# Moving chunk 6's value matmuls behind image 0's transform, and the means and variances around chunk 7's

**Profiler page.** How to read it: one execution, slowest core, us unless ns; L and a number is a source line. 1 busy time by engine, 2 the same in 40 slices (tenths; PEclk the granted TensorE clock), 3 DMA queues, 4 the chain that set the end, 5 groups by cost and what they waited for, 6 DMA issues and landing times. The chain is left out here.

```text
span 691.6 us, 14427 instructions; the slowest of 8 cores (679.5 to 691.6 us)
## 1 busy us (share of the span) xinstructions
PE 592.4 (86%) x5824; PEld 214.7 (31%) x5824; DVE 477.3 (69%) x785; ACT 334.9 (48%) x570; POOL 441.9 (64%) x307
## 2 busy tenths in 40 slices
PE   0599999995999987989999997999888887978863
PEld 0233333332222223323423422343222332333311
DVE  2789999743011112866778774989798989899993
ACT  0133223232677756666576674667633444444431
POOL 0677788844000000688889876996978778878892
PEclk9999999997999998999999998999999999999987
DMA  8989998863433460198867667765679877978874
GB/s 253 332 191 251 259 265 205 188 139 62 122 97 87 119 155 2 19 190 159 162 151 145 144 153 154 133 120 96 100 145 150 155 128 148 157 124 153 152 134 78
DMA packets 115201, 103.28 MB, mean 149 GB/s; under 512 B 71360, under 2 KB 104640, under 8 KB 113088
## 3 DMA queue, kind: packets, MB, share of 16 engines
q1 hardware_dynamic: 106064, 69.34, 38.9%
q0 software_dynamic: 9072, 33.03, 31.5%
HBM read 52.55 MB, written 66.58 MB: 172 GB/s over the span
## 5 line engine op out<-in xcount | busy, mean ns | idle before, releaser
L1362 POOL TENSOR_TENSOR sum_p<-sum_p,prod_p 128x1024 f32<-128x1024 f32 x115 | 294.3, 2559 | 30.1 <-DVE prod_p L1394 23.0
L1394 DVE TENSOR_TENSOR prod_p<-ps,val 128x1024 f32<-128x1024 f32 x115 | 135.7, 1216 | 42.8 <-POOL sum_p L1362 36.3
L1394 DVE TENSOR_TENSOR prod_d<-ps,val 128x1024 f32<-128x1024 f32 x102 | 118.3, 1214 | 17.3 <-ACT ps L1219 15.5
L989 PE MATMUL ps<-prod_d,base 64*64 64x512 f32 x816 | 103.7, 626 | 23.7 <-DVE prod_d L1394 13.2
L354 PE MATMUL ps<-x_in,bands 64*64 64x512 f32 x1024 | 118.8, 600 | 0.1
L931 PE MATMUL ps<-xh,wh 128*32 128x512 f32 x768 | 88.8, 595 | 4.4 <-ACT t L1135 1.2
L316 ACT ACTIVATE x_out<-ps,norm_b 128x512 f32<-128x512 f32 x64 | 40.5, 684 | 81.9 <-PE ps L354 81.8
L1381 DVE BATCH_NORM_STATS2 six_t<-t 128x6 f32<-128x512 f32 x32 | 19.7, 680 | 85.5 <-ACT t L1135 85.5
L958 PE MATMUL ps<-xm,base 128*32 128x256 f32 (+1 forms) x1024 | 72.1, 419 | 4.1 <-ACT acc L1207 1.1
L972 PE MATMUL ps<-t,w 128*32 128x256 f32 x1152 | 69.8, 390 | 1.5 <-ACT t L1224 1.5
L921 PE MATMUL ps<-xr,base 128*32 128x512 f32 x512 | 62.9, 626 | 6.8 <-DMA xr<-x 5.9
(11 more groups left out here) (77 smaller groups left out, 641.0 us busy)
## 6 DMA issues: line engine op xcount, KB each, us to landing
x_in<-x SPq DMA_DIRECT2D x16, 1072.0 KB, 9.1
x<-x_out SPq DMA_DIRECT2D x32, 512.0 KB, 6.9
xr<-x SPq DMA_DIRECT2D x64, 256.0 KB, 5.1
out<-x SPq DMA_DIRECT2D x128, 128.0 KB, 5.1
out<-acc POOLq DMA_DIRECT2D x32, 512.0 KB, 6.4
out<-sum_p POOLq DMA_DIRECT2D x31, 512.0 KB, 6.0
w_src<-wsrc SPq DMA_DIRECT2D x1, 384.0 KB, 24.7
w<-w2t SPq DMA_DIRECT2D x1, 288.0 KB, 24.4
```

The lines of the kernel that those rows point to most:

```text
L989: mm = nc.tensor.matmul(ps[H2 * side:H2 * side + H2, sums[a], :], same[rows, rows], d_slot(g, tap)[rows, a * HALF:(a + 1) * HALF], start=( ...
L1362: nc.gpsimd.tensor_tensor(total, total, prod_p[:, k % P_RING, :], ALU.add).then_inc(p_added, 1)
L1394: return nc.vector.tensor_tensor(dst.rearrange("p (m r w) -> p m r w", m=count, w=W), taps_of(tap).rearrange("p (m r w) -> p m r w", m=1, ...
```

**Starting point.**

| what | value |
| --- | --- |
| median of 3 runs | 694.52 us (693.97 to 695.46) |
| profiled execution | 693.43 us |
| its span, slowest core (core 0) | 691.6 us |
| spans of the other cores | 690.7 (core 7), 687.5 (core 1), 679.5 to 683.0 (the rest) |
| TensorE busy | 592.4 us (86%) |
| VectorE busy | 477.3 us (69%) |
| GpSimd busy | 441.9 us (64%) |
| ScalarE busy | 334.9 us (48%) |
| mean granted clock, core 0 | 0.961 |

**Task.**

```python
def reference(x, L0_conv_kernel, w_v, w1, gn_gamma, gn_beta, w2, b2):   # x: 16 x 512 x 64 x 64, f32
    x = x + _L0_conv_ref(_gn(x), L0_conv_kernel)        # layer 0: group norm, 4x4 blur, residual
    return x + _L1_conv_ref(_gn(x), w_v, w1, gn_gamma, gn_beta, w2, b2)

def _L1_conv_ref(x, w_v, w1, gn_gamma, gn_beta, w2, b2):
    t = relu(group_norm(d4_1x1(x, w1), gn_gamma, gn_beta, cmid))   # d4_1x1: 1x1 conv over a group of 8
    wgt = einsum('oi,bighw->boghw', w2, t) + b2         # 9 taps per position, per group element
    ...                                                 # the taps are turned for each group element
    xv = d4_1x1(x, w_v)                                 # "values"
    pats = unfold_patches(xv, 3)
    return (wv * pats).sum(axis=4)                      # 9 products of a tap and a shifted value, summed
```

**Patch.** One constant, `HELD_V = 2`, holds back `block_v` of chunks 6 and 7 of image 0, where before only chunk 7's was held back. Chunk 6's is now done behind the last inverse, where chunk 7's was. Chunk 7's is done between the means and the variances, on TensorE and on ScalarE. ScalarE evicts the variances ahead of the two copies of the edges, where before it evicted them behind. The wide ring now reaches up to the variances, so the means no longer wait for all evictions before them.

```diff
+HELD_V = 2
@@ order_at_first
         for c in range(CHUNKS):
-            if c < CHUNKS - 1:
+            if c < CHUNKS - HELD_V:
                 yield ("block_v", c, 1), QM
...
+        yield ("block_v", CHUNKS - 2, 1), QM
+        yield ("means", 0), 1
         yield ("block_v", CHUNKS - 1, 1), QM
-        yield ("means", 0), 1
         yield ("variances", 0), 1
@@
-    WIDE_MM = AT_FIRST["means", 0] - 1
+    WIDE_MM = AT_FIRST["variances", 0] - 1
@@ TensorE
-            if c < CHUNKS - 1:
+            if c < CHUNKS - HELD_V:
                 block_v(0, c)
...
-        block_v(0, CHUNKS - 1)
+        block_v(0, CHUNKS - 2)
 
         pe.wait_ge(setup, SETUP)
         pe.wait_ge(weights.w2_built, 1)
         means(0)
+        block_v(0, CHUNKS - 1)
         variances(0)
@@ ScalarE
-            if c < CHUNKS - 1:
+            if c < CHUNKS - HELD_V:
                 keep_block_v(0, c)
...
-        keep_block_v(0, CHUNKS - 1)
+        keep_block_v(0, CHUNKS - 2)
 
         act.wait_ge(setup, SETUP)
         keep_means(0)
+        keep_block_v(0, CHUNKS - 1)
+        keep_variances(0)
         edges(0)
-        keep_variances(0)
```

**Effect.** New time over old: 1.0127, so slower.

The changed kernel took 699.55 us (median of 7 runs, 695.22 to 701.37) beside 695.46 us for the kernel before in the same comparison (7 runs, 687.16 to 697.77): slower, by less than 2%. The ratio is 1.0127, with a 95% interval of 1.0078 to 1.0175. The ratios here leave out executions in which a die was disturbed or that took over 1.5% longer than the fastest of their kernel; the medians do not.

What follows compares the result with a forecast made beforehand. One chain was taken as the bound: the last chunk's load, its matmuls, norm statistics, edges, first values. Values(0) 3.2 us later, with a possible 1.7 us from the clock mostly left out, gave 698.0 us, range 695.4 to 700.2.

Steps and rivals of the forecast that it cites:

- The 3.4 us taken out become idle time, and the forward stays.: TensorE ahead of chunk 7's forward: taking out chunk 6's values only lengthens the DMA wait; the forward still starts at 245.22.
- the way to the other side: At chunk 7's forward: load lands as the shortened block ends, forward 5.4 us earlier, total 2.2 us less, 692.3; faster 0.07.
- Values(0), the first matmuls that need the copied edges, were to start 3.2 us later: Behind chunk 7's values: variances, then edges, come later, so values(0) start at about 266.3 instead of 263.07, 3.2 us later.
- the clock's term: At chunk 7's forward on core 0: a longer idle stretch can add 1.7 us, as on core 7 (5.34 against 3.64).
- Everything after it shifts with it.: From values(0) to the end: all later work moves by the same 3.2 us, as no slack was seen to absorb it.

**Why the prediction was right in its direction and too low.**

It put the time at 698.0 us, 3.5 us above the kernel before. The measured medians lie 4.1 us apart, and the ratio stands for 8.8 us (5.4 to 12.2 us; 1.27% and its bounds, of 694.52 us).

**What was the main cause.** The 16 matmuls of chunk 6's values, 3.4 us with their evictions, left a place where TensorE waited anyway, ahead of chunk 7's forward (the first matmuls that need the load of image 0's last chunk). They came to lie on the chain that leads from this forward to the first product of a tap and a value on VectorE. From the forward's start to that product, the kernel before took 28.0 us in the mean of its cores. The two kernels that have chunk 7's values between means and variances, and one wait filled with useless matmuls, took 31.4 us: that is the longer chain, +3.4 us. The changed kernel took 32.5 and, when repeated, 32.3 us: another 1 us is lost because the clock falls in the longer wait.

**"The 3.4 us taken out become idle time, and the forward stays."** In the mean of the cores this nearly held: the idle time ahead of the forward grew from 1.28 to 3.91 us, and the forward started 0.8 us earlier. The forward that releases the load, chunk 6's, did not move (its end is at 236.2 us in the mean of both kernels). But the time from there to chunk 7's forward scatters: 7.0 to 9.6 us over the cores before, where the block of matmuls alone filled 7.0 us, and 5.9 to 9.7 us after. On two cores of the changed kernel the load had landed by 5.9 us, earlier than the old block would have let the forward start; that is part of the way to the other side that the prediction named (a load that lands as the shortened block ends), and it gave these cores 1.1 us. With the 16 matmuls left out altogether the kernel took 692.68 us beside 694.68 us, with a ratio whose interval (0.9950 to 1.0031) holds no change.

**Values(0), the first matmuls that need the copied edges, were to start 3.2 us later, as the variances now come behind chunk 7's values.** This held. Means to variances went from 1.89 to 4.73 us (+2.84), variances to values(0) from 1.47 to 2.17 (+0.70), and the means came 0.24 us earlier behind the forward: 3.30 us. It did not matter for the chain which of the two places the work took: with both chunks' values ahead of the means, and the old order behind them, the forward's end to the means grew by 3.43 us instead.

**The step that failed is the size of the clock's term.** The prediction named it as something that "can bring this 1.7 us" to the forward and left most of it out of its sum, which has 0.3 us above 694.5 and 3.2. It came on seven of eight cores: there the forward took 4.95 to 6.52 us, against 3.62 to 3.64 on all cores but one before. The mean rose from 3.85 to 5.41 us, +1.56. On the slowest core of the profiled run it took 6.14 us, at a granted clock of 0.58, after 5.91 us of idle time: +2.50. When 16 useless matmuls filled that wait, the forward was back at 3.63 us, and the way from its start to the first product became 1.06 us shorter; the rest was given back as the steps from values(0) to the first product took 0.72 us longer. The Trainium skill, "TensorE: Matmul & The Clock Gate", section "HAM oscillation — how this bites in real kernels", tells of a DMA wait after which the next group of matmuls starts at the lower clock. These traces agree on seven of the eight cores, as with 6.14 us against 3.64 for the same matmuls.

**"Everything after it shifts with it."** In the means of the two profiled executions the first product came 3.7 us later (272.64 to 276.35) and the spans of the cores were 4.8 us longer (684.4 to 689.2). That the first product's shift lies so near to the forecast is in part luck: the clock added 1.2 us between the forward and the first product, and the forward started 0.8 us earlier. On the slowest cores, which are core 0 before and core 4 after, the first product moved from 272.85 to 280.15 us, and the span from 691.6 to 698.8 us. 1.24 us of these 7.30 are a forward that started later (246.46 instead of 245.22), and 6.06 us are its own and the following steps: forward +2.50, means -0.24, variances +2.84, values(0) +0.70, values(0) to taps -1.28, first tap to first product +1.54. The last two are the clock again: with chunk 7's values ahead of it, values(0) ran faster (2.79 us instead of 5.34, granted 0.98 instead of 0.58), and the taps behind the next wait ran slower (granted 0.83 instead of 1.00). But two different cores are compared here, and what makes a core the slowest lies in large part behind the first product: from there to the end these two took 418.7 us each, while the cores of all the kernels took 406 to 421 us. Core 4 of the kernel before had its first product at 274.91 us, later than core 0, and ended 8.6 us earlier.

**What was not foreseen in the second part.** With only the second part of the change (chunk 7's values between means and variances, chunk 6's left where they were) nothing lies under VectorE's statistics. On one core TensorE idled 4.14 us there, and chunk 7's values then ran at a granted clock of 0.55. Means to variances took 7.25 us in the mean, and that kernel took 701.13 us, ratio 1.0101 (1.0037 to 1.0165). With the wait filled by useless matmuls it was 4.73 us again. So chunk 6's values, where the change put them, are worth about 2.5 us to chunk 7's; the change pays for them with the forward's clock.

**What stays open** is the exact size in time. The first comparison gave +1.27% (0.78 to 1.75), a repetition +0.36% (-0.24 to +0.97). In the traces' means the way from the forward to the first product grew by 4.5 and 4.3 us, and the first product came 3.7 and 2.8 us later (0.4 to 0.65% in all). Over all seven runs of each kernel in the first comparison the means are 694.87 and 699.02 us, +4.2 us. So of the 8.8 us that the first ratio stands for, the steps show about half, and the other half has no cause that a run here shows. At most four runs of the kernel before stand behind that ratio, the fastest of 687.16 us among them. The time is that of the slowest of eight cores, and which core is slowest changes from run to run. With only the first part of the change (both chunks' values ahead of the means, the old order behind), which lengthens the chain as much as the whole change in its trace, the kernel took 696.80 us, a ratio of 1.0021 (0.9973 to 1.0068).

**What to carry to other kernels.**

Before work is moved out of a stretch, look at what ended the idle time behind it: here work that filled a wait for a load cost nothing that could be measured, and it cost its full length where the chain had no wait. Count the clock on both sides of the move, as a sum over the matmuls that follow each wait: here the lengthened wait slowed the next matmuls on seven of eight cores. Where means over cores are taken step by step from the timelines, they tell a change of 3 us apart that the time of the slowest core, which moves by several us from run to run, leaves unclear.

**What the runs showed of the hardware.**

The same idle time ahead of the forward did not always have the same effect: in the kernel before, 2.11 us on core 0 left it at 3.64 us and 2.00 us on core 7 made it 5.34; in the changed kernel, 3.59 us on core 1 left it at 3.64 and 3.59 us on core 2 made it 4.95. Useless matmuls were enough to hold the clock: put into the wait ahead of the forward they brought it to 3.62 to 3.64 us on all eight cores, and put behind the last inverse, under VectorE's statistics, they brought chunk 7's values from 6.61 us to 3.64 on core 2.
